# Cross-attention: the masked keys are made by VectorE instead of GpSimd, the context arrives transposed, and the loop is written out

**Profiler page.** The page is one execution under the profiler, slowest core; times in us unless marked ns, Lnnn a source line. Parts: engine busy times, 40 slices in busy tenths (PEclk is TensorE's granted clock), DMA queues, the critical chain, the costliest instruction groups (busy, mean ns, idle before and its releaser), DMA issues. The chain is left out here.

```text
span 2962.1 us, 35837 instructions
## 1 busy us (share of the span) xinstructions
PE 2821.0 (95%) x13034; PEld 2337.4 (79%) x13034; DVE 2419.0 (82%) x3599; ACT 1919.5 (65%) x2849; POOL 778.5 (26%) x513
## 2 busy tenths in 40 slices
PE   5799999999999999999999999999999996997989
PEld 4688888888888888888888888888888874776777
DVE  7878898889888988898889888988898855774366
ACT  5667777777777777777777777777777742443155
POOL 4003231223122312231223122312331124331313
PEclk9899999999999999999999999999999997996999
DMA  4000001000100010001000100010100014100122
GB/s 141 1 1 22 29 12 36 22 24 17 36 22 22 18 36 22 22 19 36 22 22 19 36 17 27 19 36 11 33 18 20 1 57 161 74 0 0 50 44 36
DMA packets 62469, 91.88 MB, mean 31 GB/s; under 512 B 16480, under 2 KB 42336, under 8 KB 60256
## 3 DMA queue, kind: packets, MB, share of 16 engines
q1 hardware_dynamic: 58224, 85.46, 9.2%
q0 software_dynamic: 4080, 4.27, 0.8%
HBM read 80.24 MB, written 10.38 MB: 31 GB/s over the span
## 5 line engine op out<-in xcount | busy, mean ns | idle before, releaser
L407 PE MATMUL PS<-XTHI,WHI 128*128 128x512 f32 x1536 | 624.8, 407 | 24.4 <-DVE EX L733 18.8
L409 PE MATMUL PS<-XTHI,WLO 128*128 128x512 f32 x1536 | 608.3, 396 | 0.0
L408 PE MATMUL PS<-XTLO,WHI 128*128 128x512 f32 x1536 | 604.3, 393 | 0.0
L618 ACT ACTIVATE ATT<-INV,CC,CE 128x128 f32<-128x128 f32 x1024 | 432.4, 484 | 122.7 <-PE Y L449 116.4
L449 PE MATMUL Y<-WO,ATT 128*128 128x256 f32 x2048 | 454.6, 380 | 6.6 <-ACT ATT L618 6.6
L449 PE MATMUL Y<-W2S,H 128*128 128x256 f32 x2048 | 457.5, 379 | 2.3 <-DVE T L805 1.4
L449 PEld LDWEIGHTS Y<-WO,ATT 128*128 128x128 f32 x2048 | 389.7, 190 | 63.3 <-ACT ATT L618 6.2
L449 PEld LDWEIGHTS Y<-W2S,H 128*128 128x128 f32 x2048 | 386.2, 190 | 56.4 <-DVE T L805 1.8
L323 POOL TENSOR_TENSOR RSTD<-MV,EPS 128x4 f32<-128x4 f32 x68 | 16.1, 238 | 1348.7 <-DVE MV L820 1339.3
L407 PEld LDWEIGHTS PS<-XTHI,WHI 128*128 128x128 f32 x1536 | 291.7, 190 | 90.3 <-issue 21.5
L583 ACT ACTIVATE EX<-PS,BNEG 128x512 f32<-128x512 f32 x256 | 165.8, 685 | 299.1 <-DVE INV L785 156.3
(11 more groups left out here) (201 smaller groups left out, 4881.3 us busy)
## 6 DMA issues: line engine op xcount, KB each, us to landing
STAGE<-L_attn_Wkvq SPq DMA_DIRECT2D x64, 384.0 KB, 3.2
WO<-L_attn_Wo SPq DMA_DIRECT2D x8, 1024.0 KB, 4.8
W2S<-L_attn_W SPq DMA_DIRECT2D x8, 1024.0 KB, 4.7
STAGE<-L_attn_W SPq DMA_DIRECT2D x32, 256.0 KB, 5.5
WGU<-L_ffn_r_gate SPq DMA_DIRECT2D x8, 512.0 KB, 8.8
WGU<-L_ffn_r_up SPq DMA_DIRECT2D x8, 512.0 KB, 8.6
WD<-L_ffn_r_down SPq DMA_DIRECT2D x8, 512.0 KB, 8.8
rows_in<-ZERO SPq DMA_DIRECT2D x1, 3036.0 KB, 16.7
```

Source lines behind the costliest of these rows:

```text
L407: nc.tensor.matmul(out, whi[:, kc, :], xhi[:, kc, :], start=(kc == 0), stop=False)
L408: nc.tensor.matmul(out, whi[:, kc, :], xlo[:, kc, :], start=False, stop=False)
L409: ins = nc.tensor.matmul(out, wlo[:, kc, :], xhi[:, kc, :], start=False, stop=(kc == KD - 1))
L618: ins = nc.scalar.activation(ATT[:, 2 * p + i, ss], INV[:, b, i, ss], ACT.Identity, scale=CE[:, b, k:k + 1], bias=CC[:, b, k:k + 1])
```

**Old kernel.**

| | us |
|---|---|
| median of 3 runs | 2961.05 |
| lowest and highest | 2959.04, 2965.14 |
| the profiled execution, its own time | 2964.72 |
| span of its trace | 2962.1 |
| busy in the span: PE | 2821.0 (95%) |
| DVE | 2419.0 (82%) |
| ACT | 1919.5 (65%) |
| POOL | 778.5 (26%) |

**Reference program.**

```python
qh = (q @ Wq + bq).reshape(B, LQ, HEADS, D_K).transpose(0, 2, 1, 3)
kh = (k @ Wk + bk).reshape(B, LKV, HEADS, D_K).transpose(0, 2, 1, 3)
vh = (v @ Wv + bv).reshape(B, LKV, HEADS, D_K).transpose(0, 2, 1, 3)
scores = jnp.einsum('bhqd,bhkd->bhqk', qh, kh) / np.sqrt(D_K)
out = jnp.einsum('bhqk,bhkd->bhqd', jax.nn.softmax(scores, axis=-1), vh)
return out.transpose(0, 2, 1, 3).reshape(B, LQ, D_MODEL) @ Wo + bo
...
x = x + _L0_xattn_ref(_layernorm(x, axis=-1), ctx_512, ctx_512, ...)
```

**Change tried.**

`apart` moves from GpSimd's queue to VectorE's, between passes that VectorE already makes; the context is transposed on the host, so that its copy CSEQ, its transposition on TensorE and the copy CT on ScalarE are gone; and the steps of all 16 sequences are written out on every engine.

```diff
-        sp.dma_start(self.CTXS, ctx_in.rearrange("b s d -> s b d")).then_inc(self.x_in, 16)
+        sp.dma_start(self.CTXS, ctx_in).then_inc(self.x_in, 16)
...
-                nc.gpsimd.tensor_tensor(KX[:, c, :, :], bcast(KT[:, j, c, :], CH), MASK[:, :, :], ALU.mult).then_inc(kx, 1)
...
         def steps(engine, run):
-            for j in range(2):
-                run(0, j)
-            with engine.Fori(1, SEQS // 2 - 1, 1) as i:
+            for i in range(SEQS // 2):
                 for j in range(2):
                     run(i, j)
-            for j in range(2):
-                run(SEQS // 2 - 1, j)
...
-                nc.tensor.transpose(A[:, 2 * P:3 * P], CSEQ[:, j, :], ident[:, :]).then_inc(zct_mm, 1)
...
-                    ins = nc.tensor.matmul(A[:, (2 + c) * P:(3 + c) * P], WK[:, c * P:(c + 1) * P], CT[:, j, :],
+                    ins = nc.tensor.matmul(A[:, (2 + c) * P:(3 + c) * P], WK[:, c * P:(c + 1) * P], CTXS[:, b, :],
...
-                nc.tensor.matmul(A[:, 0:D], CT[:, j, :], WV[:, :], start=True, stop=True).then_inc(v_mm, 1)
+                nc.tensor.matmul(A[:, 0:D], CTXS[:, b, :], WV[:, :], start=True, stop=True).then_inc(v_mm, 1)
...
-                nc.scalar.copy(CT[:, j, :], A[:, 2 * P:3 * P]).then_inc(zct, 1)
...
-                nc.vector.tensor_copy(CSEQ[:, j, :], CTXS[:, b, :])
...
+            def apart(b, j, c):
+
+                u = b * KD + c
+                if type(b) is int and u == 0:
+                    dve.wait_ge(mask_set, 2)
+                dve.wait_ge(kt, b + 1)
+                if not (type(b) is int and u < 2):
+                    dve.wait_ge(s_mm, u - 1)
+                nc.vector.tensor_tensor(KX[:, c, :, :], bcast(KT[:, j, c, :], CH), MASK[:, :, :], ALU.mult).then_inc(kx, 1)
...
                 shifted(b, 1)
+                if after:
+                    apart(b + 1, k, 0)
                 output(b, j, 0)
                 if after:
                     values(b + 1, k)
                 if after2:
                     normed(b + 2, j)
+                if after:
+                    apart(b + 1, k, 1)
                 if before:
                     update(b - 1)
...
+            apart(0, 0, 0)
+            apart(0, 0, 1)
             values(0, 0)
             shifted(0, 0)
...
+    out["ctx_512"] = np.ascontiguousarray(a["ctx_512"].transpose(2, 0, 1))
```

More of the change, by code:

```diff
@@ L979, in cross_attention @@
         Z = sb("XZ", [P, 2, D])
-        CSEQ = sb("XCSEQ", [P, 2, CTX])
         ZT = sb("XZT", [P, 2, KD, P])
-        CT = sb("XCT", [P, 2, P])
         QT = sb("XQT", [P, 2, KD, P])
@@ L1041, in _ @@
             pool.wait_ge(mask_set, 2)
[L1043 to L1047, removed]
-                nc.gpsimd.tensor_tensor(KX[:, c, :, :], bcast(KT[:, j, c, :], CH), MASK[:, :, :], ALU.mult).then_inc(kx, 1)
-            apart(0, 0, 0)
-            apart(0, 0, 1)
-            cross.rstd(nc, pool, HALF, 2)
-            apart(0, 1, 0)
-            apart(0, 1, 1)
-            with pool.Fori(1, SEQS // 2, 1) as i:
-                for j in range(2):
-                    for c in range(KD):
-                        apart(i, j, c)
+            cross.rstd(nc, pool, HALF, 2)
         def step(i, j):
@@ L1084, in turn_inputs @@
                 for kc in range(KD):
-                    nc.tensor.transpose(A[:, kc * P:(kc + 1) * P], Z[:, j, kc * P:(kc + 1) * P], ident[:, :])
-                nc.tensor.transpose(A[:, 2 * P:3 * P], CSEQ[:, j, :], ident[:, :]).then_inc(zct_mm, 1)
+                    ins = nc.tensor.transpose(A[:, kc * P:(kc + 1) * P], Z[:, j, kc * P:(kc + 1) * P], ident[:, :])
+                ins.then_inc(zct_mm, 1)
             def make_qk(b, j):
@@ L1172, in _ @@
             pe.wait_ge(cross.w_in, 64)
+            pe.wait_ge(cross.x_in, 32)
             pe.wait_ge(ones_set, 1)
@@ L1186, in inputs @@
                 act.wait_ge(zct_mm, b + 1)
-                nc.scalar.copy(ZT[:, j, :, :], A[:, 0:2 * P].rearrange("p (c t) -> p c t", c=KD))
-                nc.scalar.copy(CT[:, j, :], A[:, 2 * P:3 * P]).then_inc(zct, 1)
+                nc.scalar.copy(ZT[:, j, :, :], A[:, 0:2 * P].rearrange("p (c t) -> p c t", c=KD)).then_inc(zct, 1)
             def qk(b, j):
```

**Predicted.** The prediction took the cross-attention stage to be bound by TensorE. It summed 0.2 us at the start and 16 x 0.1 us for the sequences to 1.8, about 2 us: 2961 - 2 = 2959 us, range 2952 to 2964.

**After the run.** New time over old: 0.9971, so close to no change.

| | us |
|---|---|
| before, median of 7 runs | 2961.05 (2959.04 to 2965.14) |
| after, median of 7 runs | 2952.47 (2949.29 to 2957.89) |
| ratio, 95% interval | 0.9971 (0.9959 to 0.9982) |
| the profiled execution of after, its own time | 2957.89 |
| span of its trace | 2956.1 |

The kernel got faster by 0.29%, 8.6 us by the medians. In a second comparison the same kernel took 2953.68 against 2961.14 us, ratio 0.9974 (0.9963 to 0.9984), so the gain is 7.5 to 8.6 us.

What follows compares the result with a forecast made beforehand.

Steps and rivals of the forecast that it cites:

- the 2954 us of a case that did not come about: Cross-attention: context's transposition and the stall before the second weighing both leave the path, gaining 16 x 0.45, about 7 us.
- the context's transposition is in the shadow of the update: Between projection and second weighing: removing TensorE's 0.27 us transposition only lengthens its wait for VectorE's update; the period stays.
- VectorE has room for the copies: Cross-attention: masked key copies add 2.45 us per sequence, faster normalisation gives back as much; load stays near 9.5 of 12.7.
- the term of up to 0.1 us per sequence for loop handling and late keys: Cross-attention's 16 sequences: up to 0.1 us gained in each, from loop handling and from late keys in the first steps.
- a gain at the start of the stage: Start of cross-attention, where the context's transposition and copy precede the first keys: perhaps 0.2 us gained.
- the slower rival: Cross-attention: engines stall fetching written-out code while experts' weights load; half a microsecond per sequence, 2969 us; chance of slower 0.09.

**Why the prediction was right and where it failed.**

The prediction was 2959 us, range 2952 to 2964, with a chance of 0.71 that the time would stay within 0.2% and 0.20 that it would be faster. It came out at 2952.47, at the edge of the range, 0.29% faster. The range held; the likeliest case did not, and the gain was four times the 2 us forecast. That the range held was in part luck: its lower end lay near the 2954 us of a case that did not come about, the context's transposition off the path, and nothing in the forecast led to a gain of 8.6 us with the transposition in the shadow.

**The main cause** is the loop written out, and in it two hand-offs. In the hardware loop the values waited for are in registers; a register operation takes the wait, and the engine's real work starts 0.12 us later, before VectorE's update in every second sequence and before GpSimd's first masked copy in each. Both are on TensorE's path. The loop written out alone took 2954.79 us against 2960.24. The same written-out code with these two delays put back by one-column writes took 2959.79 against 2959.33 for the kernel before timed beside it, ratio 0.9999. The rest came with the keys on VectorE once the loop was written out: 2951.77 us against 2954.79, 3.0 us less.

**Right: the context's transposition is in the shadow of the update.** The full change with it and the one without differ by nothing that can be measured (0.9971 and 0.9974 against 0.9973), the steps are 12.57 us in both, and TensorE's stall before the weighing grew from 0.18 to 0.29 us in its place.

**Right: VectorE has room for the copies.** They take it 1222 ns each (forecast 1.22 us), the normalisation fell from 2459 to 405 ns (forecast 0.4 us), and VectorE is idle for 1.94 us before the update, where it was for 0.55. The keys on VectorE alone, in the loop, took 2959.94 against 2960.24 us, a ratio of 1.0001.

**Failed: the term of up to 0.1 us per sequence for loop handling and late keys, and a sum that stopped there.** The term itself was 0.15 us on the mean: a pair of steps of the loop fell from 12.66 + 12.78 to 2 x 12.57, and six pairs make 1.8 us in all. The forecast also named late keys only for the first steps. They were late in every step of the loop, by its register wait, for with GpSimd making them in written-out code the scores product took 1.88 us and not 1.97. The first steps gave 0.8 us more, which is GpSimd's doing: there the normalisation of 2.45 us beside its copy held TensorE up for 0.47 us and then the following maximum.

**Failed: the granted clock was left out of the sum.** Each short fall of TensorE's clock to 1.2 GHz, 3.4 us long, costs a step 1.7 us, and how much of them a run has went with the waits of TensorE. The mean granted clock was 0.9756 in 30 runs of the kernel before, 0.9768 with the loop written out, 0.9756 with the same code and the delays put back (0.9758 in the kernel before beside it), and 0.9777 and 0.9775 in two sets of runs of the full change. Runs of the kernel before with 0.975 had a mean span of 2959.4 us and those with 0.976 one of 2957.1, so an estimate from these is 2.3 us for a thousandth; the same difference in the other two sets of its runs is 1.5. For the written-out loop 2.3 makes 0.0012 x 2300 = 2.8 us beside the steps' 1.8, 4.6 in all, where the mean span fell by 5.0 (2958.1 to 2953.1). For the full change against the kernel before beside it, 0.0021 x 2300 = 4.8 with 1.8 for the steps and 0.8 for the first ones gives 7.4, where the mean span fell by 6.7 (2958.9 to 2952.2). The traces point the same way, weakly, as each is of one execution: steps lengthened by a fall (the last two aside, which are longer in every trace) are one and two in the two of the kernel before, two with the keys alone and one with the delays put back, and none in three written-out kernels that keep the context's transposition, one of which has a fall just before its first update. That the clock follows the delays is shown by the run that put them back; by what rule it does is not.

**Not found: a gain at the start of the stage.** The forecast had 0.2 us from transposition and copy before the first keys. From the stage's first instruction to the first transposition of weights it was 17.03 and 17.48 us in two traces of the kernel before, 17.11 and 16.95 in two of the changed one; 0.2 us can't be seen among these.

**Not found: the slower rival, engines that stall for written-out code.** Written out, the steps are even at 12.57 us where the clock holds, also while the experts' weights load. The Trainium skill, "Runtime: NRT & Kernel Launch", section "Instruction fetch mechanics", has it the other way round: fetching is sequential, and a taken branch out of the window costs a stall. No run here shows such a stall at the loop's branch, and the written-out code with the delays put back leaves at most 0.1% for it, as its ratio of 0.9999 has an interval of 0.9990 to 1.0008.

**What stays open.** Why the keys alone gained nothing in the loop, though their trace has steps and first steps shorter by 1.9 us together: by the estimate above their mean clock of 0.9753 takes back only 0.7 us of it, and nothing was run to change it alone. How the loss is shared between the two delays, as they were put back together. And what the context's removal does to the clock. It costs nothing on the mean: 0.9777 and 0.9775 against 0.9778 without it. But both traces of the full change have three falls in the same steps, the one trace of the kernel with loop and keys changed has none, and the times spread over some 8 us with it and 3 without. In those two traces most of that time came back later: from the last update to the end the clock was low for 43 us, not 55 as in the second trace of the kernel before, and that part took 242.7 us, not 246.6.

**What to carry to other kernels.**

Where two engines hand work to each other inside a hardware loop on the critical path, look at the idle time before the receiving instruction: if it is some 0.1 us longer in the loop than in a written-out step, a register operation may hold the wait, as here, and writing the loop out then gives it back each time. When such waits leave pauses on TensorE at full load, price them with the granted clock, not by their length alone: here 1.8 us of waits were 5 us of time. And before a difference between two traces is explained, take the kernel before a second time: the largest difference here, 5.7 us, belonged to one execution.

**What the hardware showed unexpectedly.**

A wait against a register delayed the work behind it by 0.12 to 0.13 us, on VectorE and on GpSimd alike, and only in every second update of VectorE and the first masked copy of a sequence on GpSimd; the others waited themselves, and why the two kinds differ is not shown.

The hold-up of 5.7 us in the first trace of the kernel before is this. For 12 us, while GpSimd scattered rows, the instructions that read TensorE's results started late: a product whose last matrix instruction ends by 2777.9 us in the records was read by ScalarE only at 2786.55. Timeline of ScalarE there:

```profile
2777.36 0.60 ACT L1505 ACTIVATE EX<-PSX 128x512 f32<-128x512 f32 x1 [4.28 <-remote]
2786.55 0.60 ACT L1505 ACTIVATE EX<-PSX 128x512 f32<-128x512 f32 x1 [8.60 <-remote]
```

The records of some semaphores are missing in that stretch. No other trace has it, and its cause is unknown.

The time outside the span also differs: 2.1 to 2.4 us on the mean in the kernels with the loop, 1.7 in all the written-out ones, also in the one with the delays put back. That is some 0.5 us of the gain, unexplained.
